# A two-phase fused kernel: group 0's prelude, the down projection's addition, and the spread of the row maxima

### Which function is being tuned?

```python
xn = layernorm(x)
x = x + linear_attention_relu3(xn) + spiking_ffn(xn)        # layer 0, 16 heads of 8
xn = layernorm(x)
q, k = rope(rmsnorm(xn) @ Wq), rope(rmsnorm(xn) @ Wk)       # layer 1, 16 heads of 8
attn = softmax(causal(q @ k.T / sqrt(8))) @ v @ Wo
h = silu(fp4_linear(xn, w_gate)) * fp4_linear(xn, w_up)     # 352 wide
x = x + attn + fp4_linear(h, w_down)                        # fp4: blocks of 16 quantised
```

### What does the change do?

Of group 0's maxima, units 0 to 15 are computed within the last batch, in the banks PB and PD; units 16 to 31 within the first four steps of group 0, ahead of a part of group 1's. Stack 0 and 1 are loaded after batch 0's parts are stored, stack 2's constant rows come by DMA from stack 0, and the last low parts are done by GpSimd within group 0. The down projection is copied from PSUM by ScalarE and added to `x_all` by GpSimd; VectorE did that from PSUM. `SHARE` has new values, and some small operations stand at other pieces.

```diff
+        dn = w_fc[:, 0:FT * C].rearrange("p (i c) -> p i c", i=FT)
-        SHARE = [10, 11, 1, 4, 13, 4, 7, 3, 10, 11, 9, 5]
+        SHARE = [13, 9, 2, 6, 14, 4, 6, 2, 8, 14, 8, 2]
+        OWN = CT * HG
+        LEAD = 8
+        own_of = [range(OWN + sum([4, 6, 2, 4][:k]), OWN + sum([4, 6, 2, 4][:k + 1])) for k in range(CT)]
+        FSHARE = [12, 5, 7, 4, 10, 11, 9, 5]
...
+        def units_in(n, k):
+            if n == NG - 1:
+                return []
+            if n > 0:
+                return [(n + 1, u) for u in units_of[k]]
+            own = [(0, u) for u in own_of[k]] if k < CT else []
+            return own + [(1, u) for u in (range(LEAD) if k == CT - 1 else first_of[k])]
-        XV_STEP, HV_STEP = 1, 5
+        XV_STEP, HV_STEP = 2, 5
+        def max_rows(n, u):
+            if n == 0 and u < OWN:
+                return PD[:, :] if u % 2 else PB[:, 0, :]
+            return PA[:, :, :].rearrange("p a b -> p (a b)")[:, 512 * max_bank(u):]
...   # SP
             for b in range(B - 1):
                 store_parts(b)
+                if b == 0:
+                    sp.wait_ge(stacks_set, 2)
+                    sp.wait_ge(parts_out, 1 + 96 * NCH)
+                    load_stack(0, 0)
+                    sp.wait_ge(stage_in, 96)
+                    load_stack(1, 1)
+            load_m(0, 0, 0)
             store_parts(B - 1)
...   # TensorE, last batch (a is None)
+                    for u in range(8):
+                        score_max(0, 0, u)            # after project(b, 1)
+                        for u in range(8, 10): ...    # after turn_xa(b, 0)
+                    for u in range(10, 14): ...       # after qk1(b, 0, 0)
+                    for u in range(14, OWN): ...      # after qk1(b, 0, 1)
+                    turn_m(0, 0)                      # after qk1(b, 1, 0)
+                    turn_xq(0)
-            pe.wait_ge(stage_in, 96)
-            for u in range(EARLY):
-                score_max(0, 0, u)
-                if u == 19:
-                    turn_m(0, 0)
-            pe.wait_ge(mT_ready, 1)
-            turn_xq(0)
...   # VectorE, last batch
+                if a is None:
+                    for u in range(4):
+                        fp4_x(0, u)
+                        row_max(0, u)
...
+                    for u in range(8, 14):
+                        row_max(0, u)
+                    rotate(b, 0, lambda: [row_max(0, u) for u in range(14, OWN)])
-            for i in range(X_STEPS + 1):
-                fp4_x(0, i)
-            for u in range(EARLY):
-                row_max(0, u)
...   # the down projection
-            def add_ffn(n):                           # VectorE
-                dve.wait_ge(down_ready, n + 1)
-                v.tensor_tensor(tiles, PD[:, 0:FT * P].rearrange("p (i c) -> p i c", i=FT), tiles,
-                                ALU.add).then_inc(x2_ready, 1)
+            def take_down(n):                         # ScalarE, after piece 16
+                act.wait_ge(down_ready, n + 1)
+                if n > 0:
+                    act.wait_ge(x2_ready, n)
+                av(dn[:, :, :], PD[:, 0:FT * P].rearrange("p (i c) -> p i c", i=FT), ACT.Copy).then_inc(dn_ready, 1)
+            def add_down(n):                          # GpSimd, step 6
+                pool.wait_ge(dn_ready, n + 1)
+                tt(tiles, tiles, dn[:, :, :], ALU.add).then_inc(x2_ready, 1)
...   # GpSimd: norm_x(0), fill_v, load_v, end_x(0), split_m(0, 0) now in the last batch; in group 0:
+                    if first and k == 0:
+                        low_difference(B - 1, 1)
+                    if first and k == 1:
+                        low_sum(B - 1, 1)
+                    if first and k == 2:
+                        low_rest(B - 1, 1)
+                    if first and k == 3:
+                        split_m(0, 1)
...
```

More of the change, by code:

```diff
@@ L226, in build @@
         ro = w2([CT, HG])
+        fax, fsx, frx = w2([XB]), w2([XB]), w2([XB])
+        fah, fsh, frh = w2([HB]), w2([HB]), w2([HB])
         xf = w2([FT, C])
@@ L316, in build @@
         stage_in = sem("stage_in")
+        third_set = sem("third_set")
         vg_ready = sem("vg_ready")
@@ L350, in build @@
         down_ready = sem("down_ready")
+        dn_ready = sem("dn_ready")
         wo_ready = sem("wo_ready")
@@ L395, in build @@
         assert u == EARLY
-        XV_STEP, HV_STEP = 1, 5
+        OWN = CT * HG
+        LEAD = 8
+        own_of = [range(OWN + sum([4, 6, 2, 4][:k]), OWN + sum([4, 6, 2, 4][:k + 1])) for k in range(CT)]
+        first_of, u, spent = [range(0)] * CT, LEAD, 0
+        FSHARE = [12, 5, 7, 4, 10, 11, 9, 5]
+        total = sum(tb + 2 for tb, _ in UNITS[LEAD:])
+        for k in range(NS - CT):
+            n0 = u
+            while u < EARLY and (spent + (UNITS[u][0] + 2) / 2) * sum(FSHARE) <= total * sum(FSHARE[:k + 1]):
+                spent += UNITS[u][0] + 2
+                u += 1
+            first_of.append(range(n0, u))
+        assert u == EARLY
+        def units_in(n, k):
[6 more added lines that the diff above has]
+        XV_STEP, HV_STEP = 2, 5
         EARLY_OUT, OUT_STEP = NCH * (B - 1), 3
@@ L482, in store_parts @@
                                          parts[:, c, z, r, :]).then_inc(parts_out, 16)
-            for b in range(B - 1):
-                store_parts(b)
             def load_stack(n, par):
@@ L493, in load_stack @@
                         sp.dma_start(dst[row:row + rows, :, :], heads.rearrange("h r t -> r h t")).then_inc(stage_in, 16)
+            for b in range(B - 1):
+                store_parts(b)
+                if b == 0:
[4 more added lines that the diff above has]
+                    load_stack(1, 1)
             def load_m(n, par, c):
@@ L498, in load_m @@
                 sp.dma_start(qst[par][KA:KM, :, c * W:(c + 1) * W], mT[0:3 * HG, c, :]).then_inc(m_in, 16)
-            sp.wait_ge(stacks_set, 2)
-            sp.wait_ge(parts_out, 1 + 96 * NCH * (B - 1))
-            load_stack(0, 0)
+            load_m(0, 0, 0)
             store_parts(B - 1)
[L504 to L507, removed]
             def sp_group(n, par, first, final):
                 if first:
-                    sp.wait_ge(stacks_set, 4)
-                if not (isinstance(n, int) and n + 2 >= NG):
+                    load_m(n, par, 1)
+                    sp.wait_ge(parts_out, 1 + 96 * NCH * B)
+                    for dst, src, row in ((qst[2], qst[0], 6 * D), (kst[2], kst[0], 6 * D), (kst[2], kst[0], KA)):
+                        end = KA if row < KA else P
+                        sp.dma_start(dst[row:end, :, :], src[row:end, :, :]).then_inc(third_set, 16)
+                    sp.wait_ge(third_set, 48)
+                if n + 2 < NG:
                     if not first:
@@ L516, in sp_group @@
                     load_stack(n + 2, (par + 2) % NST)
-                load_m(n, par, 1)
+                if not first:
+                    load_m(n, par, 1)
                 if not final:
@@ L681, in pe_batch @@
                     project(b, 1)
+                if a is None:
+                    pe.wait_ge(stage_in, 96)
+                    pe.wait_ge(drive_ready, 1 + NCH * B)
+                    for u in range(8):
+                        score_max(0, 0, u)
                 if a is not None:
@@ L700, in pe_batch @@
                     turn_xa(b, 0)
+                    if a is None:
+                        for u in range(8, 10):
+                            score_max(0, 0, u)
                     pe.wait_ge(xaT_ready, 1 + NCH * b + 1)
@@ L706, in pe_batch @@
                         pe.wait_ge(v0_taken, 1 + 2 * NCH * (a + 1))
+                    if a is None:
+                        for u in range(10, 14):
+                            score_max(0, 0, u)
                     v1(b, 0)
                     qk1(b, 0, 1)
+                    if a is None:
+                        for u in range(14, OWN):
+                            score_max(0, 0, u)
                 if a is not None:
@@ L727, in pe_batch @@
                     setup_fp4()
-            batches(pe, pe_batch)
-            phase1_over(pe)
             def score_max(n, par, u):
                 tb, j = UNITS[u]
-                used = {0: -1, 1: -1, 2: 0, 3: 0, 16: 14, 17: 16}.get(u, u - 3 if u < 16 else u - 1)
+                if n == 0 and u < OWN:
+                    used = u - 1
+                else:
+                    used = {0: -1, 1: -1, 2: 0, 3: 0, 16: 14, 17: 16}.get(u, u - 3 if u < 16 else u - 1)
                 if not (isinstance(n, int) and n == 0 and used <= 0):
@@ L743, in score_max @@
                     sw = min(512, w - s0)
-                    last = mm(PA[:, max_bank(u) + s0 // 512, 0:sw], qst[par][0:KA, j, tb * P:(tb + 1) * P],
+                    last = mm(max_rows(n, u)[:, s0:s0 + sw], qst[par][0:KA, j, tb * P:(tb + 1) * P],
                               kst[par][0:KA, j, s0:s0 + sw], start=True, stop=True)
@@ L866, in after @@
                         gate_up(n, 0)
```

(121 more changed lines are left out.)

30 lines of the change are left out of this document (13 added, 17 removed).

### What does the profiler show before the change?

The page is one execution under the profiler, slowest core; times in us unless marked ns, Lnnn a source line. Parts: engine busy times, 40 slices in busy tenths (PEclk is TensorE's granted clock), DMA queues, the critical chain, the costliest instruction groups (busy, mean ns, idle before and its releaser), DMA issues.

```text
span 947.6 us, 14530 instructions
## 1 busy us (share of the span) xinstructions
PE 767.7 (81%) x4843; PEld 390.7 (41%) x4843; DVE 718.0 (76%) x1748; ACT 494.2 (52%) x996; POOL 461.6 (49%) x677
## 2 busy tenths in 40 slices
PE   2649768777752799898898998888999989889887
PEld 1437546454541133343433433434344334343354
DVE  5795896969732988778788787787877877878733
ACT  0333324325201066666666766766666667666663
POOL 5422373453627445545455446455554564555422
PEclk9889979979967589999999999999999999999999
DMA  6100011020131222021020220220201202200002
GB/s 199 33 1 1 1 34 34 1 68 0 34 67 54 47 35 35 2 35 26 10 35 6 31 36 2 34 33 4 35 16 21 36 1 35 35 2 1 2 24 67
DMA packets 26905, 27.79 MB, mean 29 GB/s; under 512 B 3024, under 2 KB 20304, under 8 KB 26704
## 3 DMA queue, kind: packets, MB, share of 16 engines
q1 hardware_dynamic: 26832, 26.87, 14.1%
HBM read 18.08 MB, written 8.39 MB: 28 GB/s over the span
## 4 chain that ended last, share of the span: by engine, by line
PE 54%; DVE 18%; ACT 15%; issue 10%; POOL 3%; DVEq 0%; ACTq 0%; POOLq 0%
PE PC L780 14%; PE PB L755 11%; ACT area L1137 8%; PE PA L744 8%; PE PD L804 4%; PE PD L823 3%; PE PA L625 2%; PE PA L633 2%; ACT area L1087 2%; DVE area L1510 2%; DVE area L1478 2%; DVE PA L1612 2%; PE PA L587 1%; ACT area L1116 1%; PE PD L815 1%
## 5 line engine op out<-in xcount | busy, mean ns | idle before, releaser
L1612 DVE CUSTOM_DVE_ANT_0 PA<-PA,strip 128x896 f32<-128x896 f32 (+7 forms) x512 | 378.0, 782 | 65.7 <-PE PA L744 61.6
L1137 ACT ACTIVATE area<-PB 128x512 f32<-128x512 f32 (+1 forms) x512 | 284.8, 587 | 155.3 <-PE PB L755 154.9
L755 PE MATMUL PB<-area 99*128 99x512 bf16 (+3 forms) x768 | 216.6, 331 | 51.4 <-ACT area L1137 28.8
L744 PE MATMUL PA<-area 96*128 96x512 bf16 (+3 forms) x768 | 201.2, 338 | 30.7 <-DVE area L1612 28.3
L755 PEld LDWEIGHTS PB<-area 99*128 99x128 bf16 x768 | 66.4, 97 | 179.2 <-ACT area L1137 103.3
L1324 POOL TENSOR_SCALAR_AFFINE_SELECT area<-area 128x256 f32<-128x256 f32 x160 | 64.5, 407 | 130.8 <-ACT area L1137 129.5
L780 PE MATMUL PC<-area 128*32 128x512 f32 (+2 forms) x1152 | 126.2, 541 | 0.0
L744 PEld LDWEIGHTS PA<-area 96*128 96x128 bf16 x768 | 70.9, 99 | 100.6 <-DVE area L1612 60.4
L1324 POOL TENSOR_SCALAR_AFFINE_SELECT cossin<-cossin 128x512 f32<-128x512 f32 (+1 forms) x64 | 44.2, 691 | 121.1 <-ACT cossin L1137 121.1
L561 PE MATMUL PC<-ident,area 128*128 128x128 f32 x128 | 22.8, 307 | 68.0 <-DVE area L1510 37.6
L1612 DVE DVE_READ_ACCUMULATOR2_ANT area<- 128x1 f32 x512 | 73.0, 143 | 0.0
(11 more groups left out here) (154 smaller groups left out, 1298.9 us busy)
## 6 DMA issues: line engine op xcount, KB each, us to landing
qparts<-area SPq DMA_DIRECT2D x24, 128.0 KB, 2.4
kparts<-area SPq DMA_DIRECT2D x24, 128.0 KB, 2.4
area<-qparts SPq DMA_DIRECT2D x16, 192.0 KB
area<-kparts SPq DMA_DIRECT2D x16, 192.0 KB
x_all<-in SPq DMA_DIRECT2D x4, 512.0 KB, 4.1
area<-qparts SPq DMA_DIRECT2D x16, 128.0 KB
area<-kparts SPq DMA_DIRECT2D x16, 128.0 KB
out<-area SPq DMA_DIRECT2D x8, 256.0 KB, 2.3
```

Of the source, the lines that this page charges most:

```text
L744: last = mm(PA[:, max_bank(u) + s0 // 512, 0:sw], qst[par][0:KA, j, tb * P:(tb + 1) * P], kst[par][0:KA, j, s0:s0 + sw], start=True, stop= ...
L755: last = mm(PB[:, (BEFORE[k] + p) % 2, h * w:(h + 1) * w], kst[par][0:KM, HP[k] * p + h, s * P:(s + 1) * P], qst[par][0:KM, HP[k] * p + h, ...
L1137: av(probs[k % SLOTS][:, hp * p:hp * (p + 1), off:W], PB[:, (BEFORE[k] + p) % 2, 0:hp * w].rearrange("p (h t) -> p h t", h=hp), ACT.Exp).t ...
L1612: v.tensor_tensor_reduce(scores, scores, strip[:, T - w:T], 1.0, -3.4e38, ALU.add, ALU.max, mx[:, tb // CT, tb % CT, j:j + 1]).then_inc(ma ...
```

### How fast was the old version?

| | before |
|---|---|
| median of three runs | 947.85 us |
| the profiled execution's own time | 949.35 us |
| its span | 947.6 us |
| PE busy | 767.7 us, 81% |
| DVE busy | 718.0 us, 76% |
| ACT busy | 494.2 us, 52% |
| POOL busy | 461.6 us, 49% |
| mean granted TensorE clock | 0.941 |

### What was predicted before the run?

Where the change acts, the prediction took the kernel to be bound by a serial prelude between its two phases. 948 - 22 (group 0, net) - 6 (later groups) = 920 us, range 904 to 933.

### Faster or slower?

The kernel now needs 5.0% less time.

The kernel after takes 900.53 us (median of 4 runs, 895.49 to 902.69) against 947.75 us before; the ratio is 0.9496 with a 95% interval of 0.9456 to 0.9536, so 47 us are gone. The forecast was 920 us, 904 to 933.

A forecast was written before the change was run, and what follows sets the result against it.

The forecast's parts named there:

- group 0 would start near 298 us: Prelude before group 0: its start moves from 334 us to near 298 us, 36 us gained.
- 5 were charged: Last batch: allowed to grow by 5 us for the first 16 maxima and quantisation steps, as TensorE is busy there.
- group 0 would give back 14 us of it: Group 0's first four steps: other 16 maxima (17 us), partly hidden, and second-half loading charged 14 us; net 22 us.
- the estimated 6 us before step 4: Group 0 before step 4: splitting, turning and loading the second half of the maxima stands bare, 6 us.
- VectorE's addition of 424 ns and its wait of 2.8 us were mostly slack: Later groups: VectorE loses both; most of the wait was slack with TensorE 90% and VectorE 81% busy.
- The new spread of the maxima, which with the addition was given 0.4 us a group: Later groups: new spread, with the addition off VectorE, gains 0.4 us a group, 6 us.
- The way to the slower side: Down projection's copy delays exponentials, spread stalls TensorE: 1.6 us in 15 groups; group 0 keeps 20 us; about 952 us; slower 0.04.
- all later groups together would gain 6 us: Later groups: VectorE's removed addition and wait, with the new spread, gain 0.4 us a group, 6 us.

The follow-up runs named there:

- the prelude's part alone: Kernel after with only group 0's part kept; SHARE, small operations' positions and the down projection's addition on VectorE back as before: 932.31 us, ratio 0.9845.

### Why was the prediction wrong?

The main cause of the measured 47 us is one that the prediction did not price: small operations moved by a piece or a step in every group, above all the turns of the next group's inputs, which had stood right behind a long product. Put alone into the kernel before, these moves took it from 947.68 to 918.66 us, 29 us; taken out of the kernel after, they left it at 940.65 us, 40 us more than the kernel after.

In what follows, the period of a group is the distance between the hyperbolic tangents of two neighbouring groups on ScalarE, 37.66 us before and 35.33 us after. A piece is one part of a group's scores with its exponential; a group has pieces 0 to 37.

- **That group 0 would start near 298 us: right.** The first score of group 0 began at 296.81 us instead of 333.91 us, so 37 us were gained where 36 were forecast. The maxima did fit the last batch's gaps: VectorE's last rotation there ended at 296.6 us against 292.5 us, a growth of 4 us where 5 were charged.
- **That group 0 would give back 14 us of it: too little.** Between first score and group 1's tangent, the new kernel's profile has 74.8 us and the old one's 50.2 us, so 25 us were given back and 12.5 of 37 us remained. The 16 maxima in the first four steps took 21 us (297.63 to 318.63 us), not 17: VectorE waited 1.72 and 1.17 us for TensorE between them and did other small operations there; the estimated 6 us before step 4 were 8.0 us (318.63 to 326.63 us). In these 8 us lay a product of probabilities and v of 3.2 us at a granted clock of 0.50, the 1.2 GHz level, ahead of the turn of the maxima, and the transfer that loads them, 2.17 us. With the prelude's part alone the kernel took 932.31 us, 14.8 us less than before, where the prediction had 22 us.
- **That VectorE's addition of 424 ns and its wait of 2.8 us were mostly slack: right.** With the addition on VectorE again the period of a group stayed at 35.34 us (35.33 with it moved) and the kernel took 895.73 us. What VectorE saves there it did not need. The median is lower than that of the kernel after, but the periods are equal and single runs of the kernel after lie between 895.49 and 902.69 us. The difference arose before group 1's tangent, at 366.0 us against 371.6 us, where the granted clock in 290 to 310 us was 1.00 (2.4 GHz) against 0.87 and 0.84. That the moved addition costs time is not shown.
- **The new spread of the maxima, which with the addition was given 0.4 us a group: near in size, but without a working in the prediction.** The old spread in the kernel after gave a period of 35.76 us, 0.43 us more, and 904.36 us. But with the old places new spread and moved addition together cost 0.41 us a group: the period was 38.08 us with both and 37.67 us without either. So the 0.43 us come only together with the new places, which the prediction did not look at.
- **The way to the slower side, ScalarE's new copy and the new spread costing 1.6 us a group: it did not come.** With the copy gone and the addition on VectorE the period was 35.34 us, the same as with it.
- **That all later groups together would gain 6 us: the step that failed.** They gained 35.8 us. The prediction read that TensorE was 90% busy and VectorE 81%, and looked for the gain in VectorE's wait and in the spread; the moved small operations had no term in its sum. It did not look at which matmuls stood between two scores. The scores have two banks, and ScalarE empties them. At piece 24 TensorE computed a product with v and at once the next group's turns, 2.5 us without a score (618.50 to 621.04 us); ScalarE ran dry for 2.32 us and then had two copies to do before its next exponential, while TensorE waited for it, 0.71 us. With the turns before the score and the product behind it, ScalarE idled 0.24 and 0.90 us there.

That the forecast missed by 20 us and not by 30 is luck: it gave group 0's part 22 us where 12.5 to 14.8 were measured, and that hid a part of the 30 us missing in the later groups.

Where in a group the places bring their 1.91 us can be read from the starts of ScalarE's exponentials, in us, as means of six groups. "Two moves" is the kernel before with only the down projection and the next group's turns moved (934.85 us); "all moves" is the kernel before with all places and nothing else of the change (918.66 us).

| from piece to piece | before | two moves | all moves | after |
|---|---|---|---|---|
| 0 to 14 | 13.61 | 13.61 | 13.61 | 14.83 |
| 14 to 24 (down projection) | 7.84 | 7.33 | 7.83 | 6.74 |
| 24 to 31 (next group's turns) | 7.06 | 5.65 | 5.57 | 5.56 |
| 31 to 32 | 2.29 | 3.29 | 2.34 | 2.34 |
| 32 to the next group's 0 | 6.86 | 6.86 | 6.41 | 5.86 |
| period | 37.66 | 36.74 | 35.76 | 35.33 |

The stretch behind piece 24 gives 1.4 to 1.5 us in every kernel with the moved turns, most of the 1.91 us. The down projection's move looks as large in the trace, as piece 17 follows piece 16 after 1.11 us instead of 2.54; but piece 16 then came later, and by piece 24 0.5 us of it was left with two moves and nothing with all. With two moves 1.0 us was lost again between pieces 31 and 32: TensorE waited 0.83 us for VectorE, which was doing the output's normalisation, and ScalarE idled 2.67 us. With all moves that normalisation comes a step later and the loss is absent; behind piece 32, where the hidden turn moved, another 0.45 us is gained. That the normalisation and the hidden turn cause these two differences is read from their position; no run moved them, or the turns, alone. The kernel after with the old spread has the column of "all moves" to 0.01 us, so prelude and moved addition change nothing there; the new spread moves 1.2 us from behind piece 14 to ahead of it and takes 0.55 us off behind piece 32.

The parts add up. The prelude's part brought 14.8 us, the places alone in the kernel before 29.0 us and the new spread in the kernel after 3.8 us (904.36 - 900.53), 47.6 us in all; measured were 47.2 us. The 3.8 us are less than the 0.43 us a group would make, as the profiled kernel with the old spread reached group 1's tangent at 366.4 us, 5.2 us before the kernel after.

The Trainium skill, page "PSUM — Partial Sum Buffer", section "Engine vs sequencer instructions", states that matmuls start and complete in program order and that the queues of ScalarE, VectorE and GpSimd are strictly first in, first out. The traces agree: in the kernel before, the 12 matmuls of the down projection held up the score behind them for 1.44 us (612.50 to 613.94 us), though that score depended on none of them.

### What carries over to other kernels?

When a pipeline of scores and exponentials has only two buffers, list for TensorE what stands between two scores, and let no two long blocks meet: the next group's turns placed before a score instead of behind the product made the stretch after it 1.4 us shorter, at no cost in work. Then measure such a move over the whole loop and not at its own spot: in the kernel with all the moves and nothing else, 1.4 us vanished behind the down projection's old spot and came back ahead of it. A diff's small shifts by one position in a loop that runs 15 times must be priced like its large parts; here they were worth 29 us where the named parts brought 18. And before one prices a wait on an engine, see whether that wait is on the chain: VectorE's 2.4 us wait for the down projection shrank to 0.59 us in the kernel after with the addition back on VectorE, and the period was the same as without any addition there.

### What did the runs show of the hardware?

The granted clock around the prelude differs between kernels and runs: in the kernel after it was 0.84, 0.67 and 0.50 in 300 to 330 us, with the addition back on VectorE 1.00, 0.66 and 0.83 in the same windows (0.50 is the 1.2 GHz level, 1.00 that of 2.4 GHz). TensorE was busy for 81, 61 and 71% of them in the first and 65, 65 and 62% in the second, so more work did not mean the higher clock. The two profiled kernels stood 5.6 us apart at group 1's tangent, and the kernel after spreads over 7 us from run to run, while its period in the later groups of the profiled execution, at a clock of 1.00, repeats to 0.02 us. For such a kernel the period tells parts apart that the totals do not.
